# Idle identity transposes of TensorE: three groups removed, two shortened, one added

**Trace summary.** One profiled execution on the slowest core, in us unless ns is written; L12 is line 12 of the kernel. 1 busy time (PEld: TensorE's weight loads), 2 busy tenths in 40 slices (PEclk: granted clock), 3 DMA queues, 4 the chain that ended last, 5 costly groups with the idle time before them and its releaser, 6 DMA issues. The chain is left out here.

```text
span 2789.7 us, 64193 instructions
## 1 busy us (share of the span) xinstructions
PE 2473.5 (89%) x25127; PEld 1447.0 (52%) x25131; DVE 1571.1 (56%) x2607; ACT 1793.3 (64%) x2682; POOL 737.0 (26%) x1006
## 2 busy tenths in 40 slices
PE   7888888887789989987999999999999998897982
PEld 4555555555667766653334333333333337676761
DVE  4767768677776457756554445555454437840223
ACT  3443535344455435546999999999999993465541
POOL 3203021130000016861211121211211120374566
PEclk9999999999899989988999999999999999899996
DMA  7800000000200004475766656666766605587887
GB/s 251 289 31 2 1 1 1 1 1 1 48 1 1 1 12 147 141 160 120 124 124 114 119 105 108 123 126 115 127 116 115 108 16 155 166 291 244 281 286 257
DMA packets 252049, 308.90 MB, mean 111 GB/s; under 512 B 100593, under 2 KB 180209, under 8 KB 251633
## 3 DMA queue, kind: packets, MB, share of 16 engines
q1 hardware_dynamic: 237392, 269.49, 41.1%
q0 software_dynamic: 12288, 33.57, 3.5%
q10 hardware_dynamic: 2080, 1.84, 0.2%
HBM read 157.23 MB, written 147.59 MB: 109 GB/s over the span
## 5 line engine op out<-in xcount | busy, mean ns | idle before, releaser
L1816 ACT ACTIVATE at_PT<-at_pS 128x1024 f32<-128x1024 f32 (+2 forms) x1152 | 1002.3, 1247 | 9.0 <-PE at_pS L1843 8.9
L1670 POOL TENSOR_SCALAR_AFFINE_SELECT at_PT<-at_PT 128x256 f32<-128x256 f32 (+1 forms) x384 | 196.9, 522 | 820.9 <-ACT at_PT L1816 820.5
L1843 PE MATMUL at_pS<-hd_QT,hd_KT 99*32 99x512 bf16 (+3 forms) x5120 | 316.8, 351 | 7.3 <-DVE at_QT L1788 4.9
L1843 PE MATMUL at_pS<-at_QT,at_KT 99*32 99x512 bf16 (+3 forms) x5120 | 319.0, 348 | 2.7 <-issue 0.7
L1767 DVE COPY md_y<-at_pO 128x512 f32<-128x512 f32 x64 | 44.3, 692 | 473.6 <-PE at_pO L1861 468.9
L1861 PE MATMUL at_pO<-at_PT,at_V 128*32 128x512 f32 (+3 forms) x2560 | 291.6, 529 | 0.4 <-POOL at_PT L1670 0.3
L1861 PE MATMUL at_pO<-at_PT,hd_V 128*32 128x512 f32 (+3 forms) x2560 | 286.6, 529 | 0.6 <-issue 0.6
L1843 PEld LDWEIGHTS at_pS<-hd_QT,hd_KT 99*32 99x32 bf16 x5120 | 111.4, 95 | 268.2 <-ACT at_PT L1816 174.5
L1843 PEld LDWEIGHTS at_pS<-at_QT,at_KT 99*32 99x32 bf16 x5120 | 117.2, 95 | 254.8 <-ACT at_PT L1816 163.1
L2417 PE MATMUL tl_bank<-tl_W,tl_xT 128*128 x896 | 226.2, 392 | 16.4 <-issue 15.2
L457 ACT ACTIVATE la_ft<-la_ft 128x1024 f32<-128x1024 f32 x128 | 135.2, 1056 | 161.0 <-DVE la_ft L280 160.7
(11 more groups left out here) (376 smaller groups left out, 4302.1 us busy)
## 6 DMA issues: line engine op xcount, KB each, us to landing
tl_xin<-rows_in SPq DMA_DIRECT2D x56, 512.0 KB, 5.6
score_terms<-at_parts SPq DMA_DIRECT2D x60, 384.0 KB, 6.0
rows_in<-la_zeros SPq DMA_DIRECT2D x8, 2048.0 KB, 7.6
rotated_qk<-qk_qkT SPq DMA_DIRECT2D x16, 1024.0 KB, 4.5
at_qk<-rotated_qk SPq DMA_DIRECT2D x60, 256.0 KB, 4.3
rows_out<-md_y SPq DMA_DIRECT2D x28, 512.0 KB, 3.7
rows_out<-tl_yout SPq DMA_DIRECT2D x28, 512.0 KB, 3.7
rows_in<-la_zeros SPq DMA_DIRECT2D x4, 3072.0 KB, 10.8
```

Of the source, the lines that this page charges most:

```text
L1670: nc.gpsimd.affine_select(out=d, in_=d, compare_op=ALU.is_ge, fill=0.0, base=0, pattern=of, channel_multiplier=-1).then_inc(masked, 1)
L1816: nc.scalar.activation(PT[u % 6][:, 0:banks, 0:width], pS[u % 3][:, 0:banks, 0:width], ACT.Exp, scale=HD ** -0.5).then_inc(exp_done, 1)
L1843: last = mm(pS[u % 3][r:r + 32, b, col:col + 512 - off], KT[par][0:KS, h, kb * P + r:kb * P + r + 32], QT[par][0:KS, h, c * 512 + off:(c + ...
```

**Starting point.**

| | us |
|---|---|
| median of three runs | 2790.9 |
| lowest and highest | 2787.43 and 2799.24 |
| the profiled execution, its own time | 2791.45 |
| the profiled execution, its span | 2789.7 |
| PE busy | 2473.5 (89%) |
| ScalarE (ACT) busy | 1793.3 (64%) |
| VectorE (DVE) busy | 1571.1 (56%) |
| all idle turns, PE | 465 transposes, first at 10.6 us, last at 1272.4 us |

**Reference program.**

```python
x = x + linear_attention(layernorm(x))   # FAVOR features, 16 heads of 16, 64 features
x = x + soft_mixture(layernorm(x))       # soft dispatch to 16 experts x 16 slots, exact gelu
x = x + causal_attention(layernorm(x))   # rotary, 16 heads of 16, softmax over 2048 keys
x = x + top2_experts(layernorm(x))       # router over 32 experts, two chosen for each row

def linear_attention(x):
    q, k, v = heads(x @ qkv_w.T + qkv_b)
    q_p, k_p = favor_features(q, pm), favor_features(k, pm)
    out = (q_p @ (k_p.T @ v)) / (q_p @ k_p.sum(keys) + EPS)
    return merge(out) @ proj_w.T + proj_b

def soft_mixture(x):
    logits = unit(x * gamma + beta) @ unit(mu)
    slot_in = softmax(logits, over_tokens_or_experts).T @ x
    return combine @ (gelu(slot_in @ w1 + b1) @ w2 + b2)
```

**Change tried.** Three groups of turns in two functions go: 28 and 20 in the last batch of linear attention, and 12 in front of the first combine product of batches 0 and 1 of the mixture. The mixture begins with 16 turns where it had 32, the projections with 14 where they had 26. In attention 16 turns are put between the transposes of the row maxima and the wait for the shifts that are split from them. Nothing else differs.

```diff
@@ linear_attention, make_q
                         if kind == "Ea":
-                            if x == TPB - 1 and not more:
-                                idle_turns(nc, out[:, 0:P], ident, 28)
                             pe.wait_ge(exp_done, b * (2 * TPB) + TPB + x + 1)
...
                     else:
-                        if x == 3 and h == 0 and not more:
-                            idle_turns(nc, out[:, 0:P], ident, 20)
                         pe.wait_ge(q_by_dve, b * QD + q_emptied(("N", x, 1))[1] + 1)
@@ soft_mixture, product
                 pe.wait_ge(t_out, n + 1)
                 if kind == "C":
-                    if i == 0 and b < 2:
-                        idle_turns(nc, pL[n % 2][:, 0, 0:P], ident, 12)
                     pe.wait_ge(so_ready, b + 1)
@@ soft_mixture
-            idle_turns(nc, pI, ident, 32)
+            idle_turns(nc, pI, ident, 16)
             turn(0)
@@ project_qkv
-            idle_turns(nc, pT[0][:, 0, :], ident, 26)
+            idle_turns(nc, pT[0][:, 0, :], ident, 14)
             quad(0, None)
@@ attention, first
                     if a in (0, 7):
                         last.then_inc(sh_turned, 1)
+                idle_turns(nc, pS[2][:, 0, 0:P], ident, 16)
                 pe.wait_ge(sh_split, 2)
```

**Forecast.** Turns were taken to cost time only where PE holds up the next work, in stages that follow one another. 3.3 + 1.6 + 1.2 + 1.2 - 0.8 + 0.7 = 7.2 us faster gave 2784 us, range 2777 to 2793.

**Effect.** Run time stayed within half a per cent, up by 0.24%.

The changed kernel takes 2799.95 us (median of 33 runs, 2794.55 to 2809.72), the kernel before 2794.83 us beside it (33 runs, 2787.43 to 2800.65). The ratio is 1.0024, with a 95% interval of 1.0016 to 1.0032: a small slowdown, clear of the noise. The profiled execution of the changed kernel has a span of 2797.2 us, 7.5 us more than that of before.

What follows compares the result with a forecast made beforehand.

Steps and rivals of the forecast that it cites:

- 3.3 and 1.6 us from the end of linear attention: Gain at the end of linear attention from removing 28 and 20 turns (4.59 and 3.77 us), after the costs put back.
- the 1.3 put back: End of linear attention: some 1.3 us deducted for each removed group, since slow running at the lower clock falls on real products.
- priced at 0.9 us: End of linear attention: 0.9 us deducted because the second normalised half may not be there yet.
- 1.2 us at the mixture's begin: Begin of the mixture: 16 of 32 turns go, up to 3.2 us; 1.2 us gain after a late tile and slow products.
- A loss of 0.8 us: Mixture's first combine: without 12 hidden turns the wait is 4.3 us in one piece, products may run slow; 0.8 us lost.
- 1.2 us at the projections: Projections: 12 of 26 turns go, up to 2.7 us; 1.2 us gain counted, for the same reasons as at the mixture.
- 0.7 us at attention's first scores: Before attention's first scores: 16 added turns fit into PE's 4.86 us of waiting and speed the scores, 0.7 us gained.
- The other side: VectorE and ScalarE set these stages' begins, nothing won; slow clock costs some 1.5 us at four places: 2796 us. No separate chance.

**Why the prediction was wrong.**

The prediction was 7.2 us faster, 2784 us, from terms at the end of linear attention, in the mixture, at the projections and at attention's first scores. The kernel became slower by 0.24% (1.0016 to 1.0032).

**The main cause: the change moved the beginnings of PE's instruction blocks in attention, and PE runs out of instructions there.** Taking out 84 turns shortens PE's program by 168 instructions ahead of attention. Instructions arrive in packets of 16 KB, 256 each, and the blocks' beginnings now meet stretches in which the loads of score terms keep the DMA engines some 94% busy; the packet comes late. At the main stalls PE then stands 1.1 to 2.5 us without an instruction (idle time that ends on "issue" in the profile, on nothing that it shows), ScalarE behind it, and attention took 1011.29 us instead of 1004.64. Shown in both directions: the kernel before with 22 tiny matmuls (88 instructions) put into a wait of PE, no turn touched and the blocks where the changed kernel has them, was slower by 0.37% (0.23 to 0.51), with stalls at the changed kernel's places to within one matmul; with 128 tiny matmuls, two whole blocks, it was not slower (0.9995); and with the loads of score terms made small from the third iteration of attention on, the changed kernel had no stall and took 2790.60 us, against 2799.36 us with them on the same chip, while the kernel before went only from 2792.42 to 2790.33. The step that failed: the sum ended at attention's first scores and let its 7.2 us reach the end from there. Attention itself stood at nothing, without a reason given; it became 6.65 us longer.

**"3.3 and 1.6 us from the end of linear attention": right in kind, half in size.** In eleven traces (six with the change, five without) the mixture's first turn comes at 704.3 us on average instead of 706.8, 2.5 us earlier, not 4.9. Counted from the moment ScalarE lets PE go on ahead of the first group, 1.2 us come from the first and 1.1 from the second. The clock that falls on real products was priced too low for the first group: 16 products take 5.16 us instead of 3.62, and the 8 transposes ahead of them 1.97 instead of 1.04 us, 2.5 us against the 1.3 put back. In the second the clock cost what was put back (5.38 us instead of 3.96), but the wait for VectorE's next half, priced at 0.9 us, grew by 1.5, from 3.00 to 4.47 us.

**"1.2 us at the mixture's begin": wrong.** The 16 turns that went shorten the turns from 6.48 to 3.37 us, but PE then waits 2.11 us for ScalarE's copy of the transposed tile. From the first turn to the first logits it is 8.48 us instead of 8.72, and in two of the five traces with all turns it is 8.47 as well.

**"A loss of 0.8 us" at the first combine product: right in sign, too small.** The turns there were hidden, and they kept the clock up. Without them PE was idle 4.15 us and ran the products at half speed (3.75 us instead of 2.00); the lead went from 3.53 us at this product to 0.61 us at the next one of its kind (which starts at 801.65 us with the turns and at 801.04 us without), a loss of 2.9 us in this pair. Over the eleven traces the stretch between these two products takes 7.1 us without the turns and 5.2 with them, 1.9 us more; single traces with the turns were slow there too (up to 7.33).

**"1.2 us at the projections": not found.** The stage, from its first turn to attention's first transposes, takes 266.9 us in four traces without the change and 267.5 us in five with it (264.2 to 270.3; the two traces with 84 tiny matmuls in PE's wait, which they overran, are left out). In the first pair of traces about 3 us of the lead went between 1090 and 1106 us. ScalarE waits there for the stores of the values to land, 6.41 us before and 6.50 after, and PE behind it, 2.61 and 2.71. But after that wait PE's granted clock was 1.00 in the kernel before and 0.50 in the changed one: the next 12 matmuls took 3.1 and 6.1 us. Why it fell in one and not in the other was not tried.

**"0.7 us at attention's first scores": small.** From the transposes to the first exponential it is 7.66 us instead of 7.89.

So ahead of attention about 2 us remain in the traces (first exponential at 1289.4 us on average of the same five instead of 1291.6 of the same four; the five lie between 1285.6 and 1292.5), and over eleven runs each with small loads, so without stalls, none that shows: 2790.60 against 2790.33 us, each known to about 3 us.

**The other side.** The strongest way to slower was named as the low clock at four places, for 2796 us, 5 us above the kernel before. The measured medians are 5.1 us apart, so the size is near by luck; the mechanism is not the one: without stalls the kernels are level.

**What stays open.** The changed kernel with 42 tiny matmuls (168 instructions) in a wait, which put the blocks back, was still 0.16% (0.05 to 0.26) above the kernel before. Its one trace, of the fastest of its runs, shows 4.3 us of issue waits against 2.3 in the kernel before, so the same places can still stall to different lengths; whether that explains the 0.16% was not tried. Nor do the runs say why the packets come late at some block beginnings under full loads and not at the others.

**What to carry to other kernels.**

In an unrolled program like this one an edit that changes the number of instructions moves the blocks of everything behind it. Where PE shows idle time that ends on "issue", and the DMA engines are full there, count instructions from stall to stall: a spacing that fits whole blocks of 256 and not the code's period gives it away. Before the merit of an edit that changes the count is judged, test it with tiny matmuls put into a wait of PE, so that the count differs by a whole number of blocks only; and take turns out from behind a bank's wait only after adding what the next products lose at the lower clock: here 4.59 and 3.77 us of turns, taken out, brought 2.5 us at the next stage's begin.

**What the runs showed of the hardware that was not expected.**

- PE ran dry for 1.81 us at the beginning of a 16 KB block while 94.5% of the DMA engines' time went to other transfers (2.54 us at 94.0% in the same trace), and not once over 0.5 us with the same program of PE when that share was 19.4%. The late packet had landed 1.54 us before PE went on.
- A float32 matmul of 128 x 32 by 128 x 16 is two matmul records and two weight loads (168 of each for 84 calls), a float32 transpose one and one.
- After 4.15 us of idle time TensorE came back at the lower of its two clock levels (granted clock 0.50): 8 products in 3.75 us, 2.00 us at the upper one.
